# Retention layer with a mixture of experts: two expert slots planned between the early and the late ones

## The edit

Two further slots ("mid") are planned from the counts after chunk 6 and run behind the five early ones, in the same manner; 16 late slots remain. The planning stands on VectorE in pieces between the operations of chunk 7; the chunk 6 row scaling is moved behind chunk 7's last gate. The weights of all five early slots are asked for at once after the early plan. Two of the early transposes and half of the first early slot's first layer stand before chunk 7's logits on TensorE, in place of two spare matmuls; two early inputs stand before and after the x2 copy on ScalarE.

```diff
-LATE = SLOTS - EARLY
+MID = B
+AHEAD = EARLY + MID
+LATE = SLOTS - AHEAD
...
 sync:
             sp.wait_ge(early_plan, 1)
-            load_early_weights(0)
-            load_early_weights(1)
+            for a in range(EARLY):
+                load_early_weights(a)
...
-            for a in range(2, EARLY):
+            sp.wait_ge(mid_plan, 1)
+            for a in range(EARLY, AHEAD):
                 load_early_weights(a)
-            sp.wait_ge(plan_done, 1)
-            first = [first_row(EARLY)]
+            first = [first_row(g) for g in range(EARLY, AHEAD)]
             for b in range(B):
                 sp.wait_ge(pay_out_6[b], 16)
+            for g in range(EARLY, AHEAD):
+                load_rows(g, first[g - EARLY])
+            sp.wait_ge(plan_done, 1)
+            first = [first_row(AHEAD)]
+            for b in range(B):
                 sp.wait_ge(pay_out[b], 16 * (NC - 1))
...
 scalar, last_step:
+                early_input(0, experts[0])
                 copy_x2(n, bankB)
+                early_input(1, experts[1])
                 copy_logits(n, bankB)
-                for a in range(4):
+                for a in range(2, 4):
                     early_input(a, experts[a])
                 early_hidden(0, experts[0])
                 early_input(4, experts[4])
-                for a in range(1, EARLY):
+                early_hidden(1, experts[1])
+                act.wait_ge(mid_plan, 1)
+                for a in range(EARLY, AHEAD):
+                    experts.append(act.value_load(expert_i[0:1, a:a + 1], min_val=0, max_val=E - 1))
+                for a in range(2, EARLY):
+                    early_hidden(a, experts[a])
+                for a in range(EARLY, AHEAD):
+                    early_input(a, experts[a])
+                for a in range(EARLY, AHEAD):
                     early_hidden(a, experts[a])
...
 tensor, last_step:
                 rank_tokens(n - 1, bankA)
+                totals(bankA[:, 256:256 + E])
                 for j in range(4):
                     mm = project_out_pair(n, j)
                 mm.then_inc(wo_mm, 1)
-                spare_matmuls(2)
+                for a in range(2):
+                    early_turn(a)
                 pe.wait_ge(lg_done, n)
                 turn_x2(n, bankB)
-                for a in range(2):
-                    early_turn(a)
+                early_first(0, range(0, 2))
                 logits(n, bankB)
+                early_first(0, range(2, FC))
                 for a in range(2, 4):
                     early_turn(a)
-                early_first(0)
+                early_first(1)
                 rank_tokens(n, bankA)
                 totals(bankC[:, 0:E])
-                early_first(1)
                 early_turn(4)
                 early_second(0)
                 for a in range(1, EARLY):
-                    if a + 1 < EARLY:
-                        early_first(a + 1)
+                    early_first(a + 1) if a + 1 < EARLY else early_turn(EARLY)
                     early_second(a)
...
-            turn_rows(0)
-            turn_rows(1)
+            early_turn(EARLY + 1)
+            for a in range(EARLY, AHEAD):
+                early_first(a)
+            for k in range(MID):
+                turn_rows(k)
+                early_second(EARLY + k)
             for k in range(LATE):
                 first_layer(k)
...
 vector:
+            def mid_blocks():
+                full = plan[:, 0:E * (NT - B)].rearrange("p (e j) -> p e j", e=E)
+                eng.wait_ge(totals_mm, 2)
+                eng.tensor_tensor(full, bankA[0:1, 256:256 + E].unsqueeze(2).broadcast_to([1, E, NT - B]),
+                                  cst[0:1, C_STEP].rearrange("p (e j) -> p e j", e=E)[:, :, 1:NT - B + 1],
+                                  ALU.is_ge).then_inc(totals_read, 1)
+                eng.wait_ge(totals_read, 2)
+                link(eng.tensor_reduce(ntile, full, AX.X, ALU.add))
+            def mid_ends():
+                eng.tensor_tensor(step_back[:, 0:E - 1], ntile[:, 0:E - 1], early_done[:, 1:E], ALU.subtract)
+                link(eng.tensor_tensor(left, ntile, early_done, ALU.subtract))
+                link(eng.tensor_tensor_scan(tile_end, left, zero8, 0.0, ALU.add, ALU.add))
+            def mid_passed():
+                under, under2 = below[:, 0:MID, :], below2[:, 0:MID, :]
+                link(eng.tensor_tensor(under, tile_end..., ALU.is_le))
+                eng.tensor_tensor(under2, under[:, :, 0:E - 1], step_back..., ALU.mult)
+                link(eng.tensor_reduce(passed[:, 0:MID], under, AX.X, ALU.add))
+                link(eng.tensor_reduce(begun[:, 0:MID], under2, AX.X, ALU.add))
+            def plan_mid():
+                eng.tensor_copy(expert_i[:, EARLY:AHEAD], passed[:, 0:MID])
+                link(eng.scalar_tensor_tensor(out=ahead[:, 0:MID], in0=begun[:, 0:MID], scalar=-float(P), ...))
+                eng.scalar_tensor_tensor(out=row_i[:, EARLY:AHEAD], in0=passed[:, 0:MID], ...).then_inc(mid_plan, 1)
+            def blocks_done():
+                link(eng.tensor_scalar(early_end[:, 1:E + 1], tile_end, float(MID), None, ALU.min))
+                link(eng.tensor_tensor(left, early_end[:, 1:E + 1], early_end[:, 0:E], ALU.subtract))
+                link(eng.tensor_tensor(early_done, early_done, left, ALU.add))
+                eng.scalar_tensor_tensor(out=late_row, in0=early_done[:, 0:1]..., ...)
...
 vector, last_step:
                 gate(n, 0)
+                mid_blocks()
                 gate(n, 1)
-                scale_rows(n - 1, None, rows_6)
+                mid_ends()
                 gate(n, 2)
                 gate(n, 3)
+                scale_rows(n - 1, None, rows_6)
                 place_tokens(n - 1, bankA, place=to_row_6)
+                mid_passed()
                 add_last_residual(n)
                 token_stats(n)
+                plan_mid()
                 choose(n)
                 normalise_tokens(n)
                 scale_rows(n, n - 1)
                 place_tokens(n, bankA, n - 1)
+                blocks_done()
...
             for k in range(2):
-                take_rows(k)
+                take_rows(k, late_experts[k])
+                finish_early(EARLY + k)
```

More of the change, by code:

```diff
@@ L195, in preln_retention_moe_kernel @@
         b1_cur = sb("b1_cur", [P, RING, FC])
-        early_w = cst[:, C_KEY.start:C_KEY.start + 2 * EARLY * F].rearrange("p (i a n) -> p i a n", i=2, a=EARLY)
-        early_xT = state[:, :, :].rearrange("p b n -> p (b n)")[:, 0:EARLY * P].rearrange("p (a t) -> p a t", a=EARLY)
-        early_resid = rot_q[:, :, :].rearrange("p b n -> p (b n)")[:, 0:EARLY * HID].rearrange("p (a d) -> p a d", a=EARLY)
+        early_at = [C_KEY.start + 2 * F * a for a in range(EARLY + 1)] + [C_ROT.start]
+        early_w = [cst[:, c:c + 2 * F].rearrange("p (i n) -> p i n", i=2) for c in early_at]
+        early_xT = state[:, :, :].rearrange("p b n -> p (b n)")[:, 0:AHEAD * P].rearrange("p (a t) -> p a t", a=AHEAD)
+        early_resid = rot_q[:, :, :].rearrange("p b n -> p (b n)")[:, 0:AHEAD * HID].rearrange("p (a d) -> p a d", a=AHEAD)
         prob_flat = prob[:, :, :, :].rearrange("p b r n -> p (b r n)")
         early_hid = prob_flat[:, 0:2 * F].rearrange("p (a c t) -> p a c t", a=2, c=FC)
-        early_out = prob_flat[:, 2 * F:2 * F + EARLY * HID].rearrange("p (a d) -> p a d", a=EARLY)
-        early_y_bank = [bankU[1][1], bankU[0][0], bankB, bankC, bankU[1][1]]
+        early_out = prob_flat[:, 2 * F:2 * F + AHEAD * HID].rearrange("p (a d) -> p a d", a=AHEAD)
+        early_y_bank = [bankU[1][1], bankU[0][0], bankB, bankC, bankU[1][1], bankC, bankU[1][1]]
+        early_turned = [(bankU[1][1] if a == 1 else bankD)[:, P * (a == 3):P * (a == 3) + P] for a in range(AHEAD)]
         early_h_bank = [bankU[0][1], bankU[1][0]]
@@ L266, in preln_retention_moe_kernel @@
         y_mm, eo_done, resid_done = (sem(n) for n in ("y_mm", "eo_done", "resid_done"))
-        early_plan, totals_read = sem("early_plan"), sem("totals_read")
-        early_w_in = [sem(f"early_w_in{a}") for a in range(EARLY)]
+        early_plan, mid_plan, totals_read = sem("early_plan"), sem("mid_plan"), sem("totals_read")
+        early_w_in = [sem(f"early_w_in{a}") for a in range(AHEAD)]
         early_zT, early_xT_done, early_h, early_hid_done = (
@@ L334, in load_early_weights @@
                 e = sp.value_load(expert_i[0:1, a:a + 1], min_val=0, max_val=E - 1)
-                sp.dma_start(early_w[:, 0, a, :], w1_in[:, ds(e * F, F)]).then_inc(early_w_in[a], 16)
-                sp.dma_start(early_w[:, 1, a, :], w2_in.rearrange("p e c d -> p (e c d)")[:, ds(e * F, F)]).then_inc(early_w_in[a], 16)
+                sp.dma_start(early_w[a][:, 0, :], w1_in[:, ds(e * F, F)]).then_inc(early_w_in[a], 16)
+                sp.dma_start(early_w[a][:, 1, :], w2_in.rearrange("p e c d -> p (e c d)")[:, ds(e * F, F)]).then_inc(early_w_in[a], 16)
             sp.wait_ge(early_plan, 1)
-            load_early_weights(0)
```

(107 more changed lines are left out.)

## The program it belongs to

```python
# x: (2, 1024, 128); H, D, V = 8, 64, 128; E, F = 8, 512
x = x + retention(layernorm(x))          # first half
x = x + moe(layernorm(x))                # second half

def retention(x):
    q, k, v, g = x @ Wq.T, x @ Wk.T, x @ Wv.T, x @ Wg.T   # q, k rotated
    scores = (q @ k.T) * D ** -0.5 * decay                 # causal, per head
    o = layernorm_per_head(scores @ v) * gn_weight + gn_bias
    return (o * silu(g)) @ Wo.T

def moe(x):                                                # one expert per token
    assign = argmax(x @ centroids.T)
    e = assign[t]                                          # for each token t
    xn = layernorm(x[t]) * ln_g[e] + ln_b[e]
    y = relu(xn @ W1[e] + b1[e]) @ W2[e] + b2[e]
    out[t] = x[t] + y
```

## Baseline

| | |
|---|---|
| measured, median of 3 | 284.97 us (284.97 to 286.03) |
| profiled execution, its own time | 284.88 us |
| profiled execution, span | 283.0 us |
| TensorE (PE) busy | 267.0 us, 94% |
| VectorE (DVE) busy | 227.5 us, 80% |
| GpSimd (POOL) busy | 168.6 us, 60% |
| ScalarE (ACT) busy | 161.7 us, 57% |
| granted TensorE clock, mean | 0.997 |
| PE busy, 226 to 232 us | 4.76 of 6 us |
| PE busy, 232 to 240 us | 7.47 of 8 us |
| PE busy, 240 to 246 us | 4.63 of 6 us |
| PE busy, 252 to 270 us | 18.00 of 18 us |

### One profiled run, no edit

One profiled execution on the slowest core, in us unless ns is written; L12 is line 12 of the kernel. 1 busy time (PEld: TensorE's weight loads), 2 busy tenths in 40 slices (PEclk: granted clock), 3 DMA queues, 4 the chain that ended last, 5 costly groups with the idle time before them and its releaser, 6 DMA issues. The chain is left out here.

```text
span 283.0 us, 7282 instructions
## 1 busy us (share of the span) xinstructions
PE 267.0 (94%) x2379; PEld 245.5 (87%) x2379; DVE 227.5 (80%) x807; ACT 161.7 (57%) x391; POOL 168.6 (60%) x175
## 2 busy tenths in 40 slices
PE   6899999999999999999999999999999888899990
PEld 6778878999998999889988999998998778899990
DVE  4889879997887696879678878878698884899980
ACT  3860675487339725961695367538726567566730
POOL 3574527853995298349826971897066457554552
PEclk9999999999999999999999999999999999999998
DMA  6999999999980001000100010000040383363100
GB/s 204 314 379 352 386 384 386 383 386 374 425 347 8 0 2 41 0 0 0 38 0 0 0 38 1 2 26 15 0 143 9 90 294 120 100 166 96 59 18 0
DMA packets 20797, 39.53 MB, mean 140 GB/s; under 512 B 2449, under 2 KB 8596, under 8 KB 20384
## 3 DMA queue, kind: packets, MB, share of 16 engines
q1 hardware_dynamic: 19264, 35.95, 36.7%
q0 software_dynamic: 1504, 3.22, 3.3%
HBM read 17.70 MB, written 21.92 MB: 140 GB/s over the span
## 5 line engine op out<-in xcount | busy, mean ns | idle before, releaser
L396 POOL TENSOR_TENSOR yT<-yT,sg 128x512 f32<-128x512 f32 x27 | 34.6, 1304 | 46.1 <-ACT yT L562 37.7
L543 ACT ACTIVATE z<-bankU,small 128x128 f32<-128x128 f32 x124 | 45.7, 491 | 24.5 <-POOL small L385 24.5
L380 POOL TENSOR_TENSOR small<-small,half_row 128x8 f32<-128x8 f32 (+2 forms) x28 | 39.1, 1395 | 24.7 <-DVE small L1106 9.4
L562 ACT ACTIVATE yT<-bankU,gn 128x256 f32<-128x256 f32 x64 | 30.1, 577 | 13.7 <-PE bankU L770 13.7
L1103 DVE BATCH_NORM_STATS2 st_u<-bankU 128x6 f32<-128x128 f32 x128 | 26.9, 281 | 7.4 <-PE bankU L833 7.2
L833 PE MATMUL bankU<-v_sb,prob 128*128 128x128 f32 x256 | 32.6, 281 | 0.0
L833 PEld LDWEIGHTS bankU<-v_sb,prob 128*128 128x128 f32 x256 | 29.9, 191 | 1.8
L506 POOL DMA_INDIRECT out<-sg,w_raw x18 | 17.5, 970 | 16.7 <-DVE sg L1440 16.3
L812 PE MATMUL bankA<-wo,yT 128*128 128x128 f32 x224 | 26.2, 275 | 0.0
L812 PEld LDWEIGHTS bankA<-wo,yT 128*128 128x128 f32 x224 | 25.6, 192 | 0.0
L555 ACT ACTIVATE sg<-bankD 128x512 f32<-128x512 f32 (+1 forms) x8 | 4.8, 600 | 33.3 <-PE bankD L702 33.2
(11 more groups left out here) (252 smaller groups left out, 759.8 us busy)
## 6 DMA issues: line engine op xcount, KB each, us to landing
bucket<-fill SPq DMA_DIRECT2D x8, 2112.0 KB, 21.0
w<-in_w SPq DMA_DIRECT2D x2, 2048.0 KB, 17.8
w_raw<-bucket SPq DMA_DIRECT2D x23, 132.0 KB, 2.2
cst<-in_w SPq DMA_DIRECT2D x10, 256.0 KB, 3.5
cst<-in_constants SPq DMA_DIRECT2D x1, 2304.0 KB, 11.9
w_raw<-in_wqkvg SPq DMA_DIRECT2D x6, 256.0 KB, 4.4
bucket<-fill SPq DMA_DIRECT2D x1, 924.0 KB, 18.5
cst<-in_constants SPq DMA_DIRECT2D x2, 384.0 KB, 5.3
```

The lines of the kernel that those rows point to most:

```text
L380: return pool.tensor_tensor(out_ap, in_ap, half_row[:, 0:in_ap.shape[1]], ALU.pow)
L396: pool.tensor_tensor(y, y, sg[:, ds(n % 2, 1), 2 * j:2 * j + 2, :].rearrange("p a h n -> p (a h n)"), ALU.mult).then_inc(y_done, 1)
L543: a = act.activation(z[:, b, h * V:(h + 1) * V], bankU[b][h % 2][:, (h // 2) * V:(h // 2 + 1) * V], ACT.Identity, scale=rs_u[:, b, h:h + 1 ...
L562: a = act.activation(yT[:, h, :], bankU[j // 2][j % 2][:, (h % 2) * 256:(h % 2) * 256 + 256], ACT.Identity, scale=gn[:, 0, h:h + 1], bias= ...
```

## On the chip

New time over old: 1.0108, so slower.

The changed kernel takes 289.0 us in the median of four runs (287.71 to 290.23) against 285.5 us for the kernel before (284.97 to 286.11); the ratio is 1.0108, 95% interval 1.0063 to 1.0153. The profiled execution of the changed kernel took 289.92 us with a span of 288.1 us, 5.1 us longer than the span of before. That execution is one of the two longer ones (289.92 and 290.23 us; the others took 287.71 and 288.08 us), so the 5.1 us are more than the 3.5 us between the medians, and why the other two were shorter no trace shows.

What follows compares the result with a forecast made beforehand. The prediction took TensorE to bound the kernel: 3.78 us removed from the late loop, its start 2.8 us later, so its end 1.0 us earlier; net of chunk 7's delay about 0.9 us off, 284.1 us, 282.9 to 285.2 in 8 of 10 cases.

Steps and rivals of the forecast that it cites:

- the later arrival of chunk 7's rows: Ahead of the late loop: chunk 7's rows, delayed by planning, should be hidden behind the two new slots, costing nothing.
- The loop's steady rate: TensorE's late loop: slots follow every 1.89 us with no idle time, so two slots fewer remove 3.78 us.
- the start of the late loop at 244.2: TensorE: 238.63 + 0.9 + 3.6 + 0.9 + 0.2 = 244.2, so the loop starts 2.8 us later and ends 1.0 us earlier.
- the program's half-slots and ScalarE waits: TensorE before the late loop: four half-slots of about 0.9 us each, two hidden-layer waits of about 0.43 us each.
- a later chunk 7: Chunk 7's ranking and scatter: added VectorE planning delays them about 1.1 us; early first layers done by then return about 0.9.
- 1.1 us lost and 0.9 given back: About 1.1 us of planning delays chunk 7; first layers of early slots 0 and 1, done by then, return about 0.9.
- The terms for the new slots: TensorE before the late loop: second layer 0.9 us, half-slots 3.6, ScalarE waits 0.9, transposes 0.2.
- the hole ahead of the late loop: TensorE, 238.63 to 241.46 before the change: about 0.9 us of second layer, otherwise mostly waiting for chunk 7's rows.
- VectorE's planning: Twelve small operations ahead of chunk 7's choice of experts: 2.4 us, of which about 1.1 us delays ranking and scatter.
- The strongest way to the other side: Planning stretches beside GpSimd, chunk 7 slips over 3 us, kernel takes 286.5 us; chance of over 0.5% slower: 0.09.
- The forecast of 0.9 us off: Whole kernel: net gain of about 0.9 us, to 284.1 us; chance 0.58 of staying within 0.5%.

## Looking back

### Why the prediction was wrong

The main cause of the slowdown is a reused row buffer. There are 11 row buffers; the load of the twelfth slot goes into the first of them and waits until all early stores have landed. The change made seven early stores of five. TensorE wanted the twelfth slot's rows at about the same time as before (fifth in a late loop that starts 3.85 us later, instead of seventh), but the last early store was issued at 247.75 us instead of 242.95, and the load behind it at 251.01 instead of 246.50. TensorE then waited 3.38 us for that load and ran with a granted clock of 0.63 over the next 4.6 us; two slots took 9.03 us instead of 3.80. With a wait of its own for each store, and nothing else changed, the kernel took 284.67 us instead of 289.0.

- The prediction said that the late loop would run on at 1.89 us a slot and so lose 3.78 us with two slots, and that the later arrival of chunk 7's rows would be hidden behind the two new slots. The loop's steady rate is the step that failed. The first late rows did come in time (their transposes, at 242.72 and 244.27 us, have no wait for them), but the prediction did not look at the buffers that the later loads reuse: slots moved from the late to the early side lengthen the list of stores that the first reuse waits for. This wait stood in the prediction at nothing; with the slow clock behind it, it cost 5.23 us. The rate of 1.89 us itself held away from the wait.
- The prediction put the start of the late loop at 244.2 from the program's half-slots and ScalarE waits, and then took 0.1 us off the gain for a later chunk 7 (its own terms, 1.1 us lost and 0.9 given back, make 0.2). The start was 245.31 in the changed kernel and 244.27 once the register reads stood behind the early finishes again. The difference is a second cost, which the prediction did not see: two reads of expert numbers into VectorE's registers, some 1.6 us from the end of the late plan to the first finish, held up the finish that frees a bank (a buffer for TensorE's results) for the last early slot, and TensorE waited 1.45 us. With a wait of its own for each store alone the kernel took 284.67 us, and with these reads moved as well 283.74 us. The terms for the new slots came out: from the second layer of the last early slot to the late loop passed 5.52 us there (238.75 to 244.27), against 5.6 in the sum.
- The prediction read the hole ahead of the late loop in the kernel before as a wait for chunk 7's rows for the most part. Their transposes stand at 239.63 and 240.02 us; the 1.10 us of idle time behind them lasted until VectorE had read an expert number and scaled the rows (at 240.94, 0.41 us). Work fits into the hole either way, but the register read was already to be seen there.
- The prediction charged VectorE's planning with about 1.1 us ahead of chunk 7's choice of experts. The choice did start 0.77 us later, but not for that: VectorE came to the last residual 0.12 us later and then idled 0.65 us ahead of the choice. The logits were late, as TensorE now has two early transposes ahead of the transposes of the residual, and waited 0.71 and 0.20 us for their rows to be loaded. The early first layers done by then did make up for it: the first early second layer started at 231.74 us against 231.66.
- The strongest way to the other side that the prediction named was GpSimd's work stretching the planning until chunk 7's chain slips by over 3 us. Two of VectorE's late planning operations did take 1.02 and 0.79 us beside GpSimd's additions, but the chain slipped by 0.77 us; the kernel became slower by another way.
- The forecast of 0.9 us off, to 284.1 us, is about what the moved slots are worth without these two waits: with both removed the kernel took 283.74 us, ratio 0.9924 (0.9887 to 0.9962) to the kernel before, which took 285.23 us on the same chip; the profiled spans differ by 1.1 us (283.0 and 281.9). As it was written, the change was 1.1% slower.

### What to carry to other kernels

When slots of a pipeline are moved from one phase to another, count again which stores the first reuse of a buffer waits for, and when the last of them is issued; one semaphore for a whole group makes the first buffer wait for the last member. Repair the wait that ends last first: moving the register reads alone made TensorE reach the same row load earlier, and the kernel took 290.05 us and not less. A stop of some 3.4 us in a loop bound by TensorE cost 5.23 us here, as the clock fell after it.

### What was not expected of the hardware

Two register reads on VectorE took the engine's sequencer some 1.6 us (from 237.75 to 239.37, with 0.55 and 0.32 us for the two loads themselves), as long as eight of its planning operations at some 0.2 us each.

One delay is left open. In the changed kernel the second scatter of chunk 5, issued at 219.94, landed 4.46 us later, and the first early rows were asked for at 224.62 instead of 222.55. Six weight loads more were moved ahead of it (DMA share 0.72 from 215 to 218 us, where it was 0.00 before), but that share was back at 0.00 from 218 to 220 us, and no run took these loads away. With separate store waits and the register reads behind the early finishes (283.74 us) these rows were asked for at 224.6 us as well, so the delay does not set the changed kernel apart from that one; what it costs both is not shown.
